# A gated delta-rule solve: its last two doubling levels in 32x32 and 64x64 tiles of TensorE, announced loop returns, and one swap in TensorE's order

### What does this kernel compute?

```python
qkv = silu(causal_depthwise_conv(x @ W_qkv, conv_w))
q, k, v = l2norm(q) * DK ** -0.5, l2norm(k), v       # 16 heads of 128
def step(S, (qt, kt, vt, gt, bt)):                   # one token, state S is 128x128
    S = S * exp(gt)
    delta = (vt - kt @ S) * bt
    S = S + outer(kt, delta)
    return S, qt @ S
o = o * silu(gate); o = o * rsqrt(mean(o * o) + EPS) * o_norm_w
out = o @ W_o
```

### Which lines change?

Levels 5 and 6 multiply only the blocks that are not zero, in 32x32 tiles (level 5) and 64x64 tiles (level 6) of the array, chosen by `tile_position`. Level 5 has 20 products of 32 columns in place of 12 of 64, level 6 has 8 of 64 columns and 64 rows in place of 8 of 64 columns and 128 rows. The masked copy becomes a plain copy into W5 or W6, one instruction per half in place of two; ScalarE's copy of level 5 becomes three small instructions per half in place of two. TensorE gets a semaphore increment between the wait and the products in both levels. Level 4 stays, with one Lv in place of three. The loops of all five engines are opened with `hint_back_edge=True`. At the end of a step, the fifth projection goes ahead of level 6's first product.

```diff
-        Lv = sb("Lv", [P, SOLVED, U, P])
+        Lv = sb("Lv", [P, U, P])
+        W5 = sb("W5", [P, U, 32])
+        W6 = sb("W6", [P, U, 64])
...
+        def rounds(engine, n):
+            return nc.Fori(0, n, engines=bass.OrderedEngineSet([engine.engine]), hint_back_edge=True)
 
...
-                with pe.Fori(0, HP) as q:
+                with rounds(pe, HP) as q:
...
                 def copy_level(s, c, l):
-                    n = 1 << l
+                    T, X = Tm[:, (c - 1) % 2], Xm[:, ring(c, -1)]
                     for gi in range(2):
                         act.wait_ge(tx_ready.sem, tx_ready.step(s, 2 * (l - FIRST) + gi + 1))
                         b = bank[2 + gi]
-                        t1, _ = halves(grp(Tm[:, (c - 1) % 2], gi), n)
-                        _, x2 = halves(grp(Xm[:, ring(c, -1)], gi), n)
-                        if l < LEVELS - 1:
-                            nc.scalar.activation(t1, b[:, 128:256].rearrange("p (u m n) -> p u m n", u=2, n=n), ACT.Copy)
-                        nc.scalar.activation(x2, b[:, 256:384].rearrange("p (u m n) -> p u m n", u=2, n=n), ACT.Copy
-                                             ).then_inc(tx_copied.sem, 1)
+                        us = slice(2 * gi, 2 * gi + 2)
+                        if l == 4:
+                            t1, _ = halves(T[:, us], 16)
+                            _, x2 = halves(X[:, us], 16)
+                            nc.scalar.activation(t1, b[:, 128:256].rearrange("p (u m n) -> p u m n", u=2, n=16), ACT.Copy)
+                            last = nc.scalar.activation(x2, b[:, 256:384].rearrange("p (u m n) -> p u m n", u=2, n=16), ACT.Copy)
+                        elif l == 5:
+                            nc.scalar.activation(T[32:64, us, 0:32], b[32:64, 128:192].rearrange("p (u n) -> p u n", u=2), ACT.Copy)
+                            for r in (0, 64):
+                                last = nc.scalar.activation(X[r:r + 32, us, r + 32:r + 64],
+                                                            b[r:r + 32, 256:320].rearrange("p (u n) -> p u n", u=2), ACT.Copy)
+                        else:
+                            last = nc.scalar.activation(X[0:64, us, 64:P], b[0:64, 256:384].rearrange("p (u n) -> p u n", u=2), ACT.Copy)
+                        last.then_inc(tx_copied.sem, 1)
 
...
                 def mask_level(s, l):
-                    n = 1 << l
                     for gi in range(2):
                         dve.wait_ge(at_ready.sem, at_ready.step(s, 2 * (l - FIRST) + gi + 1))
                         b = bank[2 + gi]
-                        for u in range(2):
-                            l1, _ = halves(Lv[:, l - FIRST, 2 * gi + u:2 * gi + u + 1, :], n)
-                            last = nc.vector.tensor_tensor(l1[:, 0], b[:, u * 64:(u + 1) * 64].rearrange("p (m n) -> p m n", n=n),
-                                                           level_masks[:, l - 1, :].rearrange("p (m n) -> p m n", n=n), ALU.mult)
+                        us = slice(2 * gi, 2 * gi + 2)
+                        if l == 4:
+                            for u in range(2):
+                                l1, _ = halves(Lv[:, 2 * gi + u:2 * gi + u + 1, :], 16)
+                                last = nc.vector.tensor_tensor(l1[:, 0], b[:, u * 64:(u + 1) * 64].rearrange("p (m n) -> p m n", n=16),
+                                                               level_masks[:, l - 1, :].rearrange("p (m n) -> p m n", n=16), ALU.mult)
+                        elif l == 5:
+                            last = nc.vector.tensor_copy(W5[:, us, :], b[:, 0:64].rearrange("p (u n) -> p u n", u=2))
+                        else:
+                            last = nc.vector.tensor_copy(W6[64:P, us, :], b[64:P, 0:128].rearrange("p (u n) -> p u n", u=2))
                         last.then_inc(masked.sem, 1)
 
...
+                def settled():
+                    pe.sem_inc(pe_settles, 1)
+
                 def multiply_at(s, c, l):
-                    n = 1 << l
+                    A, T = AM[:, ring(c, -1), :, 0, :], Tm[:, (c - 1) % 2]
                     if l == FIRST:
                         pe.wait_ge(x_in.sem, x_in.before(s))
                         pe.wait_ge(diag_filled.sem, diag_filled.before(s))
                         pe.wait_ge(tx_copied.sem, tx_copied.before(s))
                     for gi in range(2):
+                        b = bank[2 + gi]
                         if l == FIRST and gi == 1:
                             pe.wait_ge(ss_copied.sem, ss_copied.after(min(s, SLOTS - 1) if isinstance(s, int) else s))
                         if l > FIRST:
                             pe.wait_ge(tx_copied.sem, tx_copied.step(s, 2 * (l - FIRST - 1) + gi + 1))
-                        t1, _ = halves(grp(Tm[:, (c - 1) % 2], gi), n)
+                            settled()
                         for u in range(2):
-                            last = nc.tensor.matmul(bank[2 + gi][:, u * 64:(u + 1) * 64].rearrange("p (m n) -> p m n", n=n),
-                                                    AM[:, ring(c, -1), 2 * gi + u, 0, :], t1[:, u], start=True, stop=True)
+                            v = 2 * gi + u
+                            if l == 4:
+                                t1, _ = halves(T[:, v:v + 1], 16)
+                                last = nc.tensor.matmul(b[:, u * 64:(u + 1) * 64].rearrange("p (m n) -> p m n", n=16),
+                                                        A[:, v, :], t1[:, 0], start=True, stop=True)
+                            elif l == 5:
+                                for r in (0, 64):
+                                    last = nc.tensor.matmul(b[r + 32:r + 64, u * 32:(u + 1) * 32], A[r:r + 32, v, r + 32:r + 64],
+                                                            T[r:r + 32, v, r:r + 32], start=True, stop=True, tile_position=(r, r + 32))
+                            else:
+                                last = nc.tensor.matmul(b[64:P, u * 64:(u + 1) * 64], A[0:64, v, 64:P], T[0:64, v, 0:64],
+                                                        start=True, stop=True, tile_position=(0, 64))
                         last.then_inc(at_ready.sem, 1)
 
                 def multiply_tx(s, c, l):
-                    n = 1 << l
                     x = Xm[:, ring(c, -1)]
                     for gi in range(2):
                         b = bank[2 + gi]
                         pe.wait_ge(masked.sem, masked.step(s, 2 * (l - FIRST) + gi + 1))
-                        _, x2 = halves(grp(x, gi), n)
-                        l1, _ = halves(grp(Lv[:, l - FIRST], gi), n)
+                        if l > FIRST:
+                            settled()
                         for u in range(2):
-                            if l < LEVELS - 1:
-                                nc.tensor.matmul(b[:, 128 + u * 64:128 + (u + 1) * 64].rearrange("p (m n) -> p m n", n=n),
-                                                 x[:, 2 * gi + u, :], l1[:, u], start=True, stop=True)
-                            last = nc.tensor.matmul(b[:, 256 + u * 64:256 + (u + 1) * 64].rearrange("p (m n) -> p m n", n=n),
-                                                    Lv[:, l - FIRST, 2 * gi + u, :], x2[:, u], start=True, stop=True)
+                            v = 2 * gi + u
+                            if l == 4:
+                                _, x2 = halves(x[:, v:v + 1], 16)
+                                l1, _ = halves(Lv[:, v:v + 1], 16)
+                                nc.tensor.matmul(b[:, 128 + u * 64:128 + (u + 1) * 64].rearrange("p (m n) -> p m n", n=16),
+                                                 x[:, v, :], l1[:, 0], start=True, stop=True)
+                                last = nc.tensor.matmul(b[:, 256 + u * 64:256 + (u + 1) * 64].rearrange("p (m n) -> p m n", n=16),
+                                                        Lv[:, v, :], x2[:, 0], start=True, stop=True)
+                            elif l == 5:
+                                nc.tensor.matmul(b[32:64, 128 + u * 32:128 + (u + 1) * 32], x[32:64, v, 32:64], W5[32:64, v, :],
+                                                 start=True, stop=True, tile_position=(32, 32))
+                                for r in (0, 64):
+                                    last = nc.tensor.matmul(b[r:r + 32, 256 + u * 32:256 + (u + 1) * 32], W5[r + 32:r + 64, v, :],
+                                                            x[r + 32:r + 64, v, r + 32:r + 64], start=True, stop=True,
+                                                            tile_position=(r + 32, r))
+                            else:
+                                last = nc.tensor.matmul(b[0:64, 256 + u * 64:256 + (u + 1) * 64], W6[64:P, v, :], x[64:P, v, 64:P],
+                                                        start=True, stop=True, tile_position=(64, 0))
                         last.then_inc(tx_ready.sem, 1)
 
...
                         turn_z(s, exp_ready.after(s))
```

(15 more changed lines are left out.)

### What does the profiler show before the change?

The page is one execution under the profiler, slowest core; times in us unless marked ns, Lnnn a source line. Parts: engine busy times, 40 slices in busy tenths (PEclk is TensorE's granted clock), DMA queues, the critical chain, the costliest instruction groups (busy, mean ns, idle before and its releaser), DMA issues. The chain is left out here.

```text
span 3129.1 us, 56290 instructions
## 1 busy us (share of the span) xinstructions
PE 2743.3 (88%) x16071; PEld 2121.3 (68%) x16071; DVE 1800.6 (58%) x4601; ACT 1457.5 (47%) x4052; POOL 1021.4 (33%) x3016
## 2 busy tenths in 40 slices
PE   3999999999999999999999759683999963799995
PEld 3798998998989989989899635441333322455553
DVE  3666666666667666667676341354665656434335
ACT  1676666666666667666666411032545531011110
POOL 2455554555555555555555220100000002000001
PEclk7999999999999999999999879895999986899998
DMA  1111111111111111111111010102222303000000
GB/s 47 39 43 47 42 43 39 42 46 43 35 47 42 46 37 42 46 43 36 47 43 39 16 42 0 37 0 31 38 42 47 51 12 103 1 0 0 0 0 27
DMA packets 253715, 108.20 MB, mean 35 GB/s; under 512 B 119392, under 2 KB 245728, under 8 KB 253376
## 3 DMA queue, kind: packets, MB, share of 16 engines
q1 hardware_dynamic: 253376, 104.30, 14.3%
HBM read 63.68 MB, written 23.59 MB: 28 GB/s over the span
## 5 line engine op out<-in xcount | busy, mean ns | idle before, releaser
L964 DVE SCALAR_TENSOR_TENSOR dr_conv<-PS,dr_cw,dr_conv 128x256 f32<-128x256 f32 x1185 | 571.8, 483 | 316.7 <-ACT dr_conv L818 288.5
L1097 PE MATMUL PS<-Xc,dr_Wp 128*128 128x262 f32 x1584 | 441.4, 401 | 24.3 <-DMA dr_cw<-in_conv_w 19.7
L818 ACT ACTIVATE dr_conv<-PS,dr_cw 128x256 f32<-128x256 f32 x395 | 191.5, 485 | 289.6 <-PE PS L1097 265.5
L1980 PE MATMUL PS<-XT,ex_W 128*128 x640 | 289.9, 597 | 30.7 <-PEq L1967 30.7
L1097 PEld LDWEIGHTS PS<-Xc,dr_Wp 128*128 128x128 f32 x1584 | 275.3, 194 | 54.9 <-DMA dr_cw<-in_conv_w 21.3
L1230 PE MATMUL PS<-dr_Xm,dr_Lv 128*128 128x64 f32 x1560 | 268.0, 274 | 0.0
L196 POOL TENSOR_TENSOR n_rstd<-n_rstd,half 128x16 f32<-128x16 f32 x4 | 11.6, 2896 | 779.5 <-DVE n_rstd L165 779.5
L1774 DVE TENSOR_REDUCE at_mx<-PS 128x1 f32<-128x128 f32 (+7 forms) x256 | 180.7, 751 | 123.9 <-PE PS L1649 123.9
L726 POOL TENSOR_TENSOR dr_Db<-dr_Db,dr_Dm 32x14 f32<-32x14 f32 (+6 forms) x896 | 228.4, 255 | 70.6
L1755 ACT ACTIVATE at_PT<-PS 128x512 f32<-128x512 f32 (+3 forms) x384 | 169.9, 488 | 170.9 <-PE PS L1676 133.0
L722 POOL TENSOR_TENSOR dr_Dm<-dr_Db 32x14 f32<-32x14 f32 (+6 forms) x896 | 224.6, 251 | 60.1
(11 more groups left out here) (233 smaller groups left out, 5773.4 us busy)
## 6 DMA issues: line engine op xcount, KB each, us to landing
dr_am<-dr_AM SPq DMA_DIRECT2D x64, 256.0 KB, 2.3
dr_Tm<-dr_t SPq DMA_DIRECT2D x64, 256.0 KB, 2.9
dr_Xm<-dr_x SPq DMA_DIRECT2D x64, 256.0 KB, 3.5
dr_Wp<-in_L_W_qkv SPq DMA_DIRECT2D x96, 64.0 KB, 1.9
at_qs<-at_QP SPq DMA_DIRECT2D x96, 64.0 KB
at_ks<-at_QP SPq DMA_DIRECT2D x96, 64.0 KB
ex_W<-in_w SPq DMA_DIRECT2D x1, 2560.0 KB, 15.6
dr_Wg<-in_L_W_ab SPq DMA_DIRECT2D x18, 128.0 KB, 3.4
```

The source lines that it names most:

```text
L818: nc.scalar.activation(conv[:, kind, hh::2, :], bank[i % 2][:, 0:B * CW].rearrange("p (b n) -> p b n", b=B)[:, :, 0:P], ACT.Copy, scale=cw ...
L964: ins = nc.vector.scalar_tensor_tensor(out, src[:, :, j:j + P], cw[:, hh, kind, j:j + 1], out, ALU.mult, ALU.add)
L1097: last = nc.tensor.matmul(bank[i % 2][:, 0:B * CW].rearrange("p (b n) -> p b n", b=B), Wp[:, k, kind, hh, :], Xc[:, (c + 2) % NC, k, :, :] ...
L1980: last = nc.tensor.matmul(bk[:], w[:, k, e, :], XT[:, k, ds(n * 4 * P, 4 * P)], start=(k == 0), stop=(k == KD - 1))
```

### How fast was the old version?

| | before |
|---|---|
| median of 3 runs | 3132.57 us |
| the profiled execution's own time | 3131.31 us |
| its span | 3129.1 us |
| PE busy | 2743.3 us (88%), 16071 matmul instructions |
| DVE busy | 1800.6 us (58%) |
| ACT busy | 1457.5 us (47%) |
| POOL busy | 1021.4 us (33%) |
| 300 to 500 us (delta rule): PE / DVE / ACT / POOL busy | 194.32 / 132.58 / 133.04 / 109.10 us |
| 300 to 500 us: granted TensorE clock | 0.98 |

### Faster or slower?

Run time went down by 3.1%.

The kernel after takes 3034.27 us (median of 4 runs, 3025.78 to 3047.02) where the kernel before, run beside it, takes 3133.57 us (3130.69 to 3134.75): ratio 0.9688, 95% interval 0.9652 to 0.9724, 99 us less. The profiled execution took 3031.88 us, its span is 3030.1 us.

What follows compares the result with a forecast made beforehand. TensorE was taken to set the pace, busy 25.00 of 25 us a step. Returns 27 us plus 45 us from 0.7 us a step over 64 steps made 72 us less, 3060 us; range 3005 to 3110 us.

Steps and rivals of the forecast that it cites:

- The returns: At the loop's return, TensorE rests 4.4 us; announced, about 27 of 31 us over seven returns were to go.
- The tiles: Levels 5 and 6: products were to take 2.3 to 2.8 us instead of 4.25; about 0.7 us a step net.
- The charges against the tiles: Each step: 0.9 us charged for eight tile-shape changes, eight semaphore increments and less hidden waits for VectorE's and ScalarE's copies.
- The semaphore increments: Eight a step on TensorE, counted within the 0.9 us charge without a size of their own.
- The moved projection: At the end of a step: claimed to relieve only the copy before level 6; no size of its own.

### Why the prediction came out right, and which of its terms did not

The prediction was 3060 us, 72 us less: 27 us from the loop returns and 45 us from the tiles. The kernel became 99 us faster. The direction and the main mechanism were right: TensorE set the pace of every step, so time taken out of its chain came out of the kernel. The main cause of the gain is level 5 in 32x32 tiles. With loads issued early enough, putting that level alone back on the full array lengthened every step from 23.3 to 24.59 us and the kernel from 2985.93 to 3067.23 us, and TensorE's own rows account for it; announcing the loop returns is the second cause, 41.5 us when it was done alone (3094.55 against 3136.06 us). Two terms of the sum were too small, and one loss was missing.

**The returns (27 us forecast, 41.5 us alone, 44 us by the steps).** The sum priced a return by TensorE's rest, 4.4 us, and left some of that standing. The rest went almost wholly: the step with a return took 23.50 us against 23.32. And the rest had a second price. Behind it the sixteen next instructions took 3.75 us in place of 1.95, at a granted clock of 0.56 in that stretch, so a return cost 6.5 us. The slow row was in the trace of the kernel before, right behind the rest that was counted.

**The tiles (0.7 us a step forecast, 1.45 us measured).** The products were estimated at 2.3 to 2.8 us for levels 5 and 6 together, and measured 2.0 us in place of 4.25. The estimate took 35 to 45 ns for an instruction of a 32x32 tile, and counted every one in full; within a tile they start 32 ns apart, but two or three tiles run side by side, so that 16 take 0.37 us and 24 take 0.38 us. That overlap is the mechanism that the estimate did not have. For 64x64 tiles it took 55 to 60 ns, and that is the distance, 58 ns; entry and exit make 0.67 and 0.61 us of eight. There all products of a level sit in one tile. With one of them cut for two neighbouring column tiles, twice as many instructions took the same 0.67 us, at about the same distance within each tile.

**The charges against the tiles (0.9 us forecast, about 0.8 us measured).** The sum was near, its parts were not: 2.2 us saved on the products less 0.8 us are the 1.45 us measured. (The prediction's own bounds, 1.5 to 2.0 us saved less 0.9 us, leave 0.6 to 1.1 us; its 0.7 us lies near their low end.) In the kernel after, the full-array neighbours of the small products are 0.6 us longer a step, and ScalarE's late copy of the transposed output adds a rest of 0.2 us. That the first of these is the price of changing shape was shown by small products added to the kernel with earlier loads: each, with a change there and back, cost 0.34 us. The semaphore increments were charged too. As they stand, no pause is seen behind them in the middle of the products; doubled, they opened one of 0.29 us in level 5's second product, which replaced the 0.2 us rest for ScalarE's copy, so that plain steps stayed near 23.4 us. The changes of shape and the rest for ScalarE's copy are why level 6 in tiles brought so little: with that level alone back on the full array, a step was only 0.1 us longer. In tiles its products took 0.58 us less, but the full-array products around them took 0.23 us more and the wait for ScalarE's copy 0.27 us.

**The moved projection.** It was taken to relieve only the copy ahead of level 6. That is where it acts: with it back behind the product, TensorE rested 0.38 and 0.28 us for ScalarE's copies there, and a step was 0.62 us longer. The kernel lost only 14 us by that, because the longer step shortened the waits for weights.

**The missing loss (39 us).** The sum had no term for the weights that are loaded between pairs of heads. Their transfers are issued behind the return of the inverse, which GpSimd ends at its own pace; a step that is 1.45 us shorter brings TensorE to them sooner. The rest for the next pair's weights grew from about 1 to 3.0 us, and the six busy microseconds behind it ran at a granted clock of 0.50, so that step took 28.2 us on average and up to 29.5 us instead of 23.3; the gate's weights cost another 1.8 us a pair. Issuing the same loads earlier took all of it away: 2985.93 us, 48 us below the kernel after, with the spread of its runs down from 21 to 2.6 us. On the kernel with full products and announced returns the same edit was worth 13 us (3094.55 to 3081.53), so the tiles made most of that loss.

That the forecast came as near as it did, 72 us of 99, is luck: the overlooked loss, 39 us, took back more than half of what the two terms were short, 17 and 46 us. With the loads issued early the kernel takes 2985.93 us, below the low end of the forecast, 3005 us. With plain returns the tiles gained only 33 us; with plain returns and early loads the kernel took 3029.56 us, with no wait for weights left. That the two parts of the change brought 25 us more together than apart was thus the waits for weights; plain steps took 23.3 us with either kind of return. Why plain returns made those waits longer was not taken apart further.

### What carries over to other kernels?

When an engine that sets the pace is made faster, look for what arrives at a time of its own, here weights queued behind another engine's result, and move its issue before counting the gain. Price a rest of TensorE with the slow stretch behind it, from the rows that follow the rest. Small array tiles paid here where many products alternate between tiles, and hardly where a few stay in one tile, because every excursion from the full array and back had its price, about 0.3 us, and a wait for another engine took up most of what was left. A charge that does not lengthen the step may still be there, hidden in a wait that it replaces: look at the rows, not only at the total.

### What was not expected of the hardware?

A rest of 3.0 us was followed by six busy microseconds at a granted clock of 0.50, which doubled its price. Float32 instructions started 32 ns apart within a 32x32 tile and 58 ns apart within a 64x64 tile, and neighbouring tiles started 7 ns apart: whole products in two and three 32x32 tiles came out at 23 and 16 ns an instruction, entry and exit included. An announced return cost 0.2 us in the kernel after, but 1 to 2 us again in loop bodies that held some more instructions on TensorE (steps with a return of 25.34 us with eight more increments a step, 24.71 us with eight more matmul instructions, where the others of the same kernels take about 23.4). More packets of instructions moved in those kernels, 139 in place of 133 on one queue.
